# Reordering the edge pass of a two-layer graph attention network and dividing the attention filler around the scores, on one Trainium2 core

### What does this kernel compute?

```python
def gatv2_layer(x, Ws, bs, Wd, bd, attn, src, dst):
    hs = (x @ Ws + bs).reshape(N, H, HD)
    hd = (x @ Wd + bd).reshape(N, H, HD)
    hs_e = hs[src]
    e = jax.nn.leaky_relu(hs_e + hd[dst], SLOPE)
    logits = jnp.einsum('ehd,hd->eh', e, attn)
    m = jax.ops.segment_max(logits, dst, num_segments=N)
    ex = jnp.exp(logits - m[dst])
    s = jax.ops.segment_sum(ex, dst, num_segments=N)
    alpha = ex / s[dst]
    out = jax.ops.segment_sum(alpha[..., None] * hs_e, dst, num_segments=N)
    return jax.nn.elu(out).reshape(N, DM)
...
scores = jnp.einsum('bhqd,bhkd->bhqk', q, k) / math.sqrt(D)
attn = jax.nn.softmax(jnp.where(causal, scores, NEG_INF), axis=-1)
y = jnp.einsum('bhqk,bhkd->bhqd', attn, v)
```

### Which lines change?

In the edge pass the repeated tiles move from the front of the queue to its end; `hd` is loaded and split before any tile is worked on, and GpSimd, after its first four gathers, waits until `hd` is in. The logits of the first 39 groups of four leave in batches as before, those of the last three groups tile by tile; the addresses of the repeated tiles are read at the start of the stage instead of between the writes. The logits are read back by two queues, half each. The penalty table `pen` is made once, in an earlier stage, instead of in each layer, and VectorE instead of GpSimd clears `acc`.

In the attention each step holds one product grain instead of up to two. A grain's first two of six column blocks are issued ahead of the step's scores and the rest behind them, and the last transposing grains move to the end of a pair's steps and into the first step of the next pair. The scores wait only for the grains that they read.

```diff
+                    for k, e in enumerate((0, CE - 1)):
+                        ch.do(nc.vector.tensor_scalar(pen[:, k, :], dstc[:, :], dstc[:, e:e + 1], -BIG, ALU.not_equal,
+                                                      ALU.mult))
                     dve.wait_ge(key_turned, 1)
...
-                IT = FIX + ET
+                IT = ET + FIX
                 GR = -(-IT // 4)
-                HELD = 3
+                HELD = ET // 4
...
+                def load_logits(eng, k):
+                    eng.wait_ge(l_done, GR)
+                    eng.wait_ge(l_fixed, 16 * FIX)
+                    for g in range(GH // 2 * k, GH // 2 * k + GH // 2):
+                        eng.dma_start(lt[g * CH:g * CH + CH, :], logit_dram[g, 0:ETP * EP]
+                                      .rearrange("(c e) -> c e", e=CE)).then_inc(lt_in, 16)
...
+                        fix_at = [nc.sync.value_load(fix_to[0:1, k:k + 1], min_val=0, max_val=ETP + NT - 2)
+                                  for k in range(FIX)]
...
-                        for k in range(FIX):
-                            t = nc.sync.value_load(fix_to[0:1, k:k + 1], min_val=0, max_val=ETP + NT - 2)
-                            j = k % 4
-                            sp.dma_start(logit_tiles[:, bass.ds(t, 1), :].rearrange("h a e -> h (a e)"),
-                                         lg_held[32 * j:32 * j + GH, k // 4, :]).then_inc(l_fixed, 16)
-                        sp.wait_ge(l_fixed, 16 * FIX)
+                        for i in range(4 * HELD, IT):
+                            if i % 4 == 0:
+                                sp.wait_ge(l_taken, i // 4 + 1)
+                            logits_of = lg_held[32 * (i % 4):32 * (i % 4) + GH, i // 4 - HELD, :]
+                            if i < ET:
+                                sp.dma_start(logit_tiles[:, i, :], logits_of).then_inc(l_early, 16)
+                                continue
+                            if i == ET:
+                                sp.wait_ge(l_early, 16 * (ET - 4 * HELD))
+                                for k in range(2):
+                                    sp.wait_ge(l_out[k], 16 * 4 * len(OUTS[k::2]))
+                            sp.dma_start(logit_tiles[:, bass.ds(fix_at[i - ET], 1), :].rearrange("h a e -> h (a e)"),
+                                         logits_of).then_inc(l_fixed, 16)
+                        load_logits(sp, 0)
...
                         for i in range(IT):
-                            q = q_of(i)
+                            q = hs_q[i]
                             free(q - R)
...
+                            at = i if i < ET else ETP + i - ET
+                            gather(hs_dram, q % R, src_item[:, at:at + 1])
+                            if i in hd_q:
+                                q = hd_q[i]
+                                free(q - R)
+                                gather(hd_dram, q % R, dst_idx[:, i:i + 1] if i < ET else dst_fix[:, i - ET:i - ET + 1])
+                            if i == 3:
+                                for s in hd_in:
+                                    pool.wait_ge(s, 16)
...
-                                pool.wait_ge(expanded, ET)
-                                nc.gpsimd.memset(acc[:, :, :], 0.0).then_inc(cleared, 1)
...
-                        for i in range(FIX):
-                            add(i)
-                            if i < NT // 2:
-                                low(2 * i)
-                                low(2 * i + 1)
                         for b in range(2):
                             spread_rows(b)
+                        for w in range(NT):
+                            low(w)
                         b, g = 2, 0
-                        for i in range(FIX, IT):
+                        for i in range(IT):
                             add(i)
...
+                        ch.do(nc.vector.memset(acc[:, :, :], 0.0))
                         dve.wait_ge(lt_in, 16 * GH)
...
+                        for w in range(NT):
+                            high(w)
                         for i in range(IT):
-                            if i < NT // 2:
-                                high(2 * i)
-                                high(2 * i + 1)
                             relu(i)
+                        load_logits(act, 1)
...
-            GRAINS = [(0, 1), (2,), (3,), (4,), (5,), (6, 7), (8,), (9,), (10,), (11,)]
-            SPLITS = {3: 0, 6: 1, 8: 2}
+            SPLITS = {3: 0, 6: 1, 9: 2}
+            LEAD = 2
...
-                        pe.wait_ge(made_act, 9 * i + 9)
-                        pe.wait_ge(made_dve, 3 * i + 3)
+                        pe.wait_ge(made_act, 9 * i + 6 if i else 9)
...
                     for g in range(ALL):
+                        i, s = divmod(g, STEPS)
+                        if s == 0 and i > 0:
+                            grain(i, 11)
+                        elif 0 < s < 9 and i + 1 < PAIRS:
+                            grain(i + 1, s, 0, LEAD)
+                        elif s == 9 and i + 1 < PAIRS:
+                            grain(i + 1, 9)
                         if not early(g):
                             scores(g)
-                        if g // STEPS + 1 < PAIRS:
-                            for u in GRAINS[g % STEPS]:
-                                grain(g // STEPS + 1, u)
+                        if s == 0 and i + 1 < PAIRS:
+                            grain(i + 1, 0)
+                        elif s < 9 and i + 1 < PAIRS:
+                            grain(i + 1, s, LEAD, KC)
+                        elif i + 1 < PAIRS:
+                            grain(i + 1, 10)
                         if g >= 1:
                             read_out(g - 1)
```

More of the change, by code:

```diff
@@ L136, in build @@
         src_item = sb("src_item", [128, ETP + 3 * (NT - 1)], I32, edge)
+        dst_idx = sb("dst_idx", [128, ETP], I32, edge)
         dst_fix = sb("dst_fix", [128, NT - 1], I32, edge)
@@ L145, in build @@
         pens = sb("pens", [128, 2, 256], F32, edge)
-        dstc = sb("dstc", [128, CE], F32, edge)
+        pen = sb("pen", [128, 2, CE], BF16, edge)
         change = sb("change", [128, CE + 1], F32, edge)
@@ L245, in build @@
             even = sb("even", [128, NT - 1], F32, ctx)
+            dstc = sb("dstc", [128, CE], F32, ctx)
             dc_i = sb("dc_i", [128, CE], I32, ctx)
@@ L588, in build @@
                 FIX = NT - 1
-                IT = FIX + ET
+                IT = ET + FIX
                 GR = -(-IT // 4)
-                HELD = 3
+                HELD = ET // 4
                 W2 = DX // 2
                 BATCH = 4
[L595 to L599, removed]
+                spread_items = list(range(ET))
+                place_of = {i: e for e, i in enumerate(spread_items)}
+                hs_q, hd_q = {}, {}
+                for i in range(IT):
+                    hs_q[i] = len(hs_q) + len(hd_q)
+                    if i not in place_of:
+                        hd_q[i] = len(hs_q) + len(hd_q)
                 def slot(i):
-                    return q_of(i) % R
+                    return hs_q[i] % R
                 def group_items(g):
@@ L609, in build @@
                 AG = PG + FIX
-                Q0 = 2 * FIX + ET + (2 * FIX + ET) % 2
+                Q0 = len(hs_q) + len(hd_q)
+                Q0 += Q0 % 2
                 DVE_HEADS = 4
@@ L618, in pair_slot @@
                     return (Q0 + 2 * r) % R
-                gathers = [*range(2 * FIX + ET), *(Q0 + 2 * r + u for r in range(AG) for u in range(pair_tiles(r)[1]))]
+                gathers = sorted([*hs_q.values(), *hd_q.values(),
+                                  *(Q0 + 2 * r + u for r in range(AG) for u in range(pair_tiles(r)[1]))])
                 nth = {q: sum(o % R == q % R for o in gathers[:k + 1]) for k, q in enumerate(gathers)}
+                in_logits = {q: i // 4 for i, q in hs_q.items()}
+                in_add = {q: i for i, q in hd_q.items()}
                 gs = sb("gs", [128, R, DX], F32, ctx)
@@ L631, in build @@
                 lg = sb("lg", [128, 2, 4, EP], F32, ctx)
-                lg_held = sb("lg_held", [128, HELD, EP], F32, ctx)
+                lg_held = sb("lg_held", [128, GR - HELD, EP], F32, ctx)
                 ohT = sb("ohT", [P, 2, BATCH * EP], F32R, ctx)
@@ L649, in build @@
                 lt, fwd, bwd = (rz_flat[:, k * CE:(k + 1) * CE] for k in range(3))
-                pen = rz_flat[:, 3 * CE:4 * CE].bitcast(BF16).rearrange("p (k e) -> p k e", k=2)
-                picks = rz_flat[:, 4 * CE:4 * CE + 512].rearrange("p (k e) -> p k e", k=2)
+                picks = rz_flat[:, 3 * CE:3 * CE + 512].rearrange("p (k e) -> p k e", k=2)
                 neg = rz_flat[0:P, 0:4 * D].rearrange("p (b d) -> p b d", b=4)
@@ L668, in build @@
                 (lt_in, v3, ends_ready, ends_turned, end_row_ready, ends_spread, less_ready, ex_ready, e_turned,
-                 exT_ready, exT_act, cleared, fix_ready) = (sem(n) for n in (
```

(128 more changed lines are left out.)

2 lines of the change are left out of this document (removed).

### What does the profiler show before the change?

How to read it: one execution, slowest core, us unless ns; L and a number is a source line. 1 busy time by engine, 2 the same in 40 slices (tenths; PEclk the granted TensorE clock), 3 DMA queues, 4 the chain that set the end, 5 groups by cost and what they waited for, 6 DMA issues and landing times. The chain is left out here.

```text
span 4248.2 us, 62059 instructions
## 1 busy us (share of the span) xinstructions
PE 3334.2 (78%) x22393; PEld 2889.8 (68%) x22393; DVE 2139.4 (50%) x3153; ACT 1477.5 (35%) x3333; POOL 856.2 (20%) x839
## 2 busy tenths in 40 slices
PE   3939987947579959902888885539999999999992
PEld 2938874527568845502767763339999999999992
DVE  4435557885345558876343331514545545545543
ACT  2014436961034448832333331103223232232230
POOL 1024454731144437621000000120000000000002
PEclk9969998978789979955999998759999999999996
DMA  2157765832367748812001202044334333344333
GB/s 105 59 167 227 219 199 190 305 126 93 103 205 215 215 140 297 284 42 97 25 16 40 64 1 93 13 136 147 127 119 142 130 131 132 114 142 141 107 107 120
DMA packets 226787, 566.66 MB, mean 133 GB/s; under 512 B 25085, under 2 KB 125633, under 8 KB 226496
## 3 DMA queue, kind: packets, MB, share of 16 engines
q0 software_dynamic: 68800, 312.74, 23.3%
q1 hardware_dynamic: 156441, 246.06, 17.6%
q10 hardware_dynamic: 1255, 3.84, 0.2%
HBM read 507.22 MB, written 55.30 MB: 132 GB/s over the span
## 5 line engine op out<-in xcount | busy, mean ns | idle before, releaser
L756 POOL DMA_INDIRECT gs<-hs_dram,src_item x682 | 667.3, 978 | 620.2 <-PE gnn_ L1014 341.7
L1053 PE MATMUL gnn_<-gs,oh 128*125 128x388 f32 x1400 | 466.5, 496 | 8.7 <-ACT gs L1095 6.4
L821 DVE TENSOR_TENSOR gs<-gs,gnn_ 128x776 f32<-128x776 f32 x314 | 302.0, 962 | 271.1 <-PE gnn_ L982 262.3
L1072 ACT ACTIVATE rz<-gnn_ 128x384 f32<-128x384 f32 x664 | 290.6, 488 | 390.7 <-PE gnn_ L995 389.5
L1094 ACT ACTIVATE gs<-gs,exT 128x96 f32<-128x96 f32 x1400 | 402.8, 362 | 47.7 <-DMA gs<-hs_dram,src_item 41.2
L1849 PE MATMUL ring_<-xT_high,wf_high 128*128 128x390 f32 x1152 | 397.4, 345 | 13.7 <-DVE xT_low L1982 10.7
L1053 PEld LDWEIGHTS gnn_<-gs,oh 128*125 128x125 f32 x1400 | 253.6, 189 | 221.1 <-DVE oh L908 63.3
L1849 PE MATMUL accu_<-hid_high,wj_high 128*128 128x390 f32 x1152 | 400.6, 348 | 0.0
L1849 PE MATMUL ring_<-xT_high,wf_low 128*128 128x390 f32 x1152 | 395.2, 343 | 0.0
L1849 PE MATMUL ring_<-xT_low,wf_high 128*128 128x390 f32 x1152 | 394.5, 342 | 0.0
L1849 PE MATMUL accu_<-hid_high,wj_low 128*128 128x390 f32 x1152 | 393.9, 342 | 0.0
(11 more groups left out here) (346 smaller groups left out, 6047.5 us busy)
## 6 DMA issues: line engine op xcount, KB each, us to landing
wf<-in_L_ffn_exp_fc_w_dram SPq DMA_DIRECT2D x96, 768.0 KB, 6.0
wj<-in_L_ffn_exp_proj_w_dram SPq DMA_DIRECT2D x96, 768.0 KB, 4.4
gs<-hs_dram,src_item POOLq DMA_INDIRECT x682, 4.7
drow<-drel_dram SPq DMA_DIRECT2D x78, 125.0 KB
slot_in<-zero SPq DMA_DIRECT2D x1, 9360.0 KB
xs<-slot_in POOLq DMA_DIRECT2D x8, 1152.0 KB
slot_out<-ys POOLq DMA_DIRECT2D x8, 1152.0 KB, 5.0
hs_dram<-x SPq DMA_DIRECT2D x20, 378.9 KB
```

What stands on the lines that cost most here:

```text
L756: nc.gpsimd.indirect_dma_start(out=gs[:, s, :], out_offset=None, in_=table, in_offset=bass.IndirectOffsetOnAxis(ap=at, axis=0)).then_inc(g ...
L821: nc.vector.tensor_tensor(to, to, ex_p[i % 2][:, :, 0:W2], ALU.add).then_inc(z_ready, 1)
L1053: ins = nc.tensor.matmul(sums[r % SUMS][0:P, k, 0:W2], oh[:, o + u, :], gs[:, s + u, k * W2:k * W2 + W2], start=(u == 0), stop=(u == n - 1))
L1072: nc.scalar.activation(rz[:, i % 8, 384 * half:384 * half + 384], zt[n % 3][:, 0:384], ACT.Relu).then_inc(relu_done, 1)
```

### What were the times without the change?

| what | value |
| --- | --- |
| time, median of 3 runs | 4247.44 us (4243.98 to 4250.78) |
| the profiled execution's own time | 4249.67 us |
| its span | 4248.2 us |
| TensorE busy | 3334.2 us (78%) |
| VectorE busy | 2139.4 us (50%) |
| ScalarE busy | 1477.5 us (35%) |
| GpSimd busy | 856.2 us (20%) |
| first pass over the edges, second layer | about 1132 to 1527 us of the span |
| attention steps | about 2010 to 2600 us of the span |

### What happened to the run time?

The edit saved 2.4% of the run time.

The changed kernel takes 4144.8 us, as the median of four runs (4139.89 to 4149.73), beside 4245.71 us for the kernel before in the same runs: a ratio of 0.9761, with a 95% interval of 0.9744 to 0.9778. That is 101 us less, about twice what was forecast, and outside the forecast's range.

A forecast was written before the change was run, and what follows sets the result against it. Waits were taken to set the pace: hd's load, GpSimd's gathers, the read-back, TensorE's copies. 4247 us less 49 (46 for two layers and 7 for attention, less 4 for the penalty table) gave about 4198 us, range 4165 to 4235.

The forecast's parts named there:

- the edge pass: Edge pass of each graph layer: start, end and read-back together save about 23 us per layer, 46 us for two.
- the attention: Attention steps: leading blocks fill part of TensorE's 51.4 us of waits for copies before scores; 7 us taken off.
- the leading blocks help only in steps whose scores aren't issued early: Attention: a condition limiting how much of the copy waits the leading blocks fill; part of the 7 us, no own size.
- less filler then covers the exponentials: Attention: blocks moved ahead of scores leave less work to cover the exponentials; part of the 7 us, no own size.
- The start of the edge pass: First edge pass of each layer: with hd loaded first, the first regular tile comes near 1170 us, about 30 us sooner.
- The tiles at the end: End of the edge pass: nine moved repeated tiles, two gathers each, paced by GpSimd's queue; 20 us given back.
- The read-back: Last copy of logits to scan: addresses read ahead and two queues cut 23.7 us to some 10, 13 us less.
- The stretch with the penalty table in the set-up: Set-up: the penalty table now stands ahead of a layer norm on the same engine; 4 us added.
- The forecast's strongest way to the other side: hd's load keeps its pace, pipeline idle, repeated tiles cost 25 us more, attention waits longer: 4262 us; chance of slower 0.08.

### Why was the prediction wrong?

The direction was right, and the edge pass came out near its forecast, though by terms that offset each other. The size failed at one term, the attention: put at 7 us, it measured 62 us by the traces, from the first product grain to the last read-out, and 69 us, give or take 10, as the difference between the kernel with the edge change alone and the whole change.

**The attention, main cause.** Dividing the product grains around the scores and placing one in each of nine steps filled TensorE's waits in a chain that repeats sixty times: it went from 85% to 96% busy, and the attention from 582.1 to 519.8 us. The forecast saw that TensorE waits 51.4 us for copies ahead of the scores, and then marked its gain down by two steps that both failed. First, it held that the leading blocks help only in steps whose scores aren't issued early. No step has its scores early: by the code every step's scores start in the first bank, so that each shares banks with the step before, and the trace shows it as 58 waits for copies in 60 steps. The leading blocks stand ahead of the scores in eight of the ten steps of each of the first five pairs of heads; the other two hold a transposing grain there, save the very first, and the last pair has no products to fill with. Over those five pairs the wait fell from 52.5 to 11.4 us, in the last pair it stayed (11.0 and 10.6 us). Second, it held that less filler then covers the exponentials. With the division alone added to the old grouping, TensorE's wait for the exponentials stayed at 15.5 us; the new placing alone took it to 10.6 us, the whole change to 10.3 us. The division is worth 27 us by itself (attention 555.5 us, with the edge change alone 582.3 us) and 35 us beside the rest: with it alone undone the attention took 555.3 us instead of 519.8 us, the kernel 4182.5 us instead of 4144.8 us, and the wait for the copies rose from 22 to 59 us.

**What the sum left out.** The forecast had no term for where the grains stand, nor for ScalarE's order. Before, the first and the sixth step of a pair held two product grains and took 13.8 us each, while the last three steps had none. With one product grain in each of nine steps, but neither the division nor ScalarE's new order, the attention took 565.3 us, 17 us less than that of before, and the kernel 4190.6 us beside 4213.4 us. ScalarE's order, the evacuation of a grain behind both exponentials instead of between them, was worth another 10 us without the division, and 4 us in the whole change: putting the old order back there gave an attention of 523.8 us. That is 58.5 us for division and placing together at the old order, 14.7 us more than the two bring one by one; it fits that a step without a product grain has nothing to divide.

**The start of the edge pass.** The forecast said that hd's load is held up by gathers on the same transfer engines, and that the first regular tile would come 30 us sooner. It came 22.7 us sooner behind the start of the stage. With the hold on GpSimd's gathers taken out, hd's last cast came 11.5 us later and the kernel took 21 us more, which bears out the reason. Of the 7.3 us that are missing, 5.2 us fit the reads of the nine addresses, which now stand ahead of the load in SP's program; this was not tested by itself.

**The tiles behind it.** The 157 regular tiles took 301.9 us instead of 319.1 us, 17.2 us less in the second layer, for which the forecast had no term. The starts of the tiles in both traces show where. 6.7 us lie in the first eight. Before, TensorE was busy for 8.2 and 9.9 us of the first two stretches of 10 us, from 1203 us on, and its granted clock was 0.80 and 0.83 of full, between its two levels; after, from 1165 us on, it was busy for 10.0 and 9.0 us at 0.93 and 1.00. Ahead of both it had been mostly idle (busy for 17.0 of 69 us before, 2.2 of 48 us after, the clock at or near half). The rest, 10.5 us, comes in small steps behind, and VectorE's eight waits for the one-hot matrix's index rows, 11.3 us in all before and none there after, fit it in size and place.

**The tiles at the end.** Put at 20 us per layer, as the issuing of two gathers for each, they cost 28.4 us. VectorE waited 17.6 us for their gathers to land, and GpSimd 10.5 us for slots, which the sum did not hold.

**The read-back.** Put at 13 us per layer, it gave 10.2 us (13.6 us instead of 23.7 us from the last copy of logits to the scan). The late writes left that path, as forecast: the last is issued 1.2 us behind the last copy instead of 16.7 us. But the read-back on two queues took 9.0 us from its first issue to the scan, on one queue 6.1 us; why was not tested.

**Net of the edge pass.** 23 us per layer were forecast, 18.4 and 21.6 us measured; the two layers with the edge change alone came to 32 us, give or take 8. That this is near is partly luck: in the second layer the start, the end and the read-back fell short by 18.5 us together, and the faster tiles, which the forecast did not hold, gave 17.2 us. The stretch with the penalty table in the set-up got 2.6 us longer, where 4 us were put down. The forecast's strongest way to the other side, 4262 us, came true in all its conditions but one: the load kept its pace of 6 us a part, TensorE stood idle for it (one wait of 44.8 us), and the repeated tiles cost over 25 us at the end. But the load brought its first part 13.0 us behind its issue instead of 23.4 us, and the attention's exponentials were not uncovered.

### What carries over to other kernels?

Where an engine waits in a chain that repeats, look at every repetition for what filler is at hand, and count which steps hold two units and which hold none: here placing the same work evenly brought 17 us of 582 us by itself, cutting each unit in two around the wait 27 us, and both together more than the sum. Before a gain is marked down by a condition in the code ("only if scores are early"), check in the trace how often the condition is true; the number of waits, 58 in 60 steps, stood there. Work moved from the front of a queue to its end can cost more there, and still pay, if it clears the way for a load that everything waits for. A sum that comes out near says little of its terms: read each term by its own marks.

### What did the runs show of the hardware?

Transfers that GpSimd issues delay a load on another queue as a whole: with twelve gathers instead of four under way the first of five parts was cast 11.7 us later behind the start of the stage (29.7 instead of 18.0 us), while the parts behind it kept a pace of 6 us either way. The Trainium skill, "DMA: Bandwidth & Descriptors", section "Issuing engines are not separate DMA queues", says that transfers from all engines end up on the same 16 DMA engines and interleave; the traces agree, with that 11.7 us.

Nine reads of an address from the chip's memory into SP's registers, placed at the head of its program, put 5.6 us between two of its transfers (1116.67 and 1122.27 us) that were 0.4 us apart before (1131.57 and 1131.98 us): 0.58 us for one read, on the path to hd's load. The Trainium skill, "DMA: Bandwidth & Descriptors", section "Latency and other measured facts", gives about 600 ns as the floor of a `tensor_load`. If that is the instruction behind such a read, which no run here shows, this trace agrees.
